# Mixture routing: first tokens from packed groups of four, statistics in two parts, normalising on GpSimd

## The diff under test

Statistics are taken of the first eight tiles (in the order of the chunks) without a wait, the inverse deviation is formed, then the same for the other 24. GpSimd normalises, into a buffer for each chunk, and multiplies the weights. ScalarE exponentiates straight from PSUM with the negated maximum as bias, eight instructions a chunk; the division by the sum of exponentials is left out, since the chosen weights are divided by their own sum. In place of transposing the mask, TensorE multiplies it by a matrix that adds four neighbouring tokens as 8, 4, 2, 1: 128 partitions x 512 groups. A group's key is 16 times its rank plus its bits; one pass of 16 rounds takes the first 128 groups, their bits are unpacked into 512 tokens, and a second pass takes the first 128 tokens. The loops over chunks are unrolled. The experts are as before.

The diff, cut to its core (buffers and semaphores that only follow from it are left out, and so are lines that are only removed from the functions shown above):

```diff
+    PACK = 4
+    PW = P // PACK
+    HALF = T // 2
...
+rows = sb("rows", [P, NC, GT, ROW], F32)
+hT = sb("hT", [P, 4, 2, KD, P], F32)
+ntop = sb("ntop", [P, 2, GT], F32)
+ex = sb("ex", [P, 2, GT, E], F32)
+mask = sb("mask", [P, 2, GT, E], F32)
+wraw = sb("wraw", [P, 2, GT, E], F32)
+keys = sb("keys", [P, HALF // PACK], F32)
+groups = sb("groups", [P, CAP], F32)
+near = sb("near", [P, CAP], F32)
+base = sb("base", [P, CAP], F32)
+lowest = sb("lowest", [P, CAP], F32)
+bits = sb("bits", [P, PACK, CAP], F32)
+rem = sb("rem", [P, PACK, CAP], F32)
+tokens = sb("tokens", [P, CAP, PACK], F32)
...
-ps_l = pb("ps_l", [P, 512], F32)
+ps_l = [pb(f"ps_l{i}", [P, 512], F32) for i in range(2)]
...
+pack_of, weight_of = route[:, 0:PW], route[:, PW:PW + HALF // PACK]
+half_of, slot_no = route[:, PW + HALF // PACK:PW + HALF // PACK + 1], route[:, PW + HALF // PACK + 1:PW + HALF // PACK + 2]
+def tile_of(n):
+    c, j = divmod(n, GT)
+    return GA * c + j // 2 + NT // 2 * (j % 2)
+PARTS = ((0, GT), (GT, NT))
...
-    sp.dma_start(keyval[:], keyval_dram).then_inc(landed, 16)
-    sp.dma_start(slot_no[:], slot_no_dram).then_inc(landed, 16)
+    sp.dma_start(route[:], route_dram).then_inc(landed, 16)
...
-    with sp.Fori(0, NC // 2) as i:
-        for par in range(2):
-            c = 2 * i + par
-            for half in range(2):
-                sp.wait_ge(w_ready, START + 2 * c + half + 1)
-                sp.dma_start(rows_dram[bass.ds((c * GA + NT // 2 * half) * P, GA * P), :].rearrange("(t p) r -> p t r", p=P),
-                             by_half(rows[:, par])[:, :, half, :]).then_inc(rows_out, 16)
+    for c in range(NC):
+        for half in range(2):
+            sp.wait_ge(rows_ready, START + 2 * c + half + 1)
+            at = (c * GA + NT // 2 * half) * P
+            sp.dma_start(rows_dram[at:at + GA * P, :].rearrange("(t p) r -> p t r", p=P),
+                         by_half(rows[:, c])[:, :, half, :]).then_inc(rows_out, 16)
...
+    def pack(c):
+        pe.wait_ge(mask_ready, START + c + 1)
         for a in range(GA):
+            at = PW * (GA * c + a)
+            mm = nc.tensor.matmul(ps_m[:, at:at + PW], mask[:, c % 2, 2 * a:2 * a + 2, :].rearrange("p h e -> p (h e)"), pack_of,
+                                  start=True, stop=True)
+        mm.then_inc(packed, 1)
+    pe.wait_ge(landed, START + 32)
+    for c in range(NC):
+        for a in range(GA):
+            to_features(c, a)
             if a >= 1:
                 logits(c, a - 1)
+            elif c >= 1:
+                logits(c - 1, GA - 1)
+            if a == GA - 2 and c >= 2:
+                pack(c - 2)
+    logits(NC - 1, GA - 1)
+    pack(NC - 2)
+    pack(NC - 1)
...
+    def root(i):
+        lo, hi = PARTS[i]
+        act.wait_ge(var_ready, START + i + 1)
+        nc.scalar.activation(rstd[:, 1, lo:hi], rstd[:, 0, lo:hi], ACT.Sqrt).then_inc(std_ready, 1)
...
     def exponentials(c):
-        act.wait_ge(diff_ready, START + c + 1)
-        nc.scalar.activation(ex[:], diff[:], ACT.Exp).then_inc(ex_ready, 1)
-    with act.Fori(0, NC // 2) as i:
+        act.wait_ge(ntop_ready, START + c + 1)
+        for j in range(GT):
+            ins = nc.scalar.activation(ex[:, c % 2, j, :], ps_l[c % 2][:, E * j:E * j + E], ACT.Exp, bias=ntop[:, c % 2, j:j + 1])
+        ins.then_inc(ex_ready, 1)
+    root(0)
+    for c in range(NC):
         for a in range(GA):
-            to_features(2 * i, a)
-        for a in range(GA):
-            if a == 2:
-                exponentials(2 * i)
-            to_features(2 * i + 1, a)
-        exponentials(2 * i + 1)
+            to_features(c, a)
+            if a == 1 and c == 0:
+                root(1)
+            if a == 1 and c >= 1:
+                exponentials(c - 1)
+    exponentials(NC - 1)
...
+    def normalize(c):
+        pool.wait_ge(ln_ready, START + (1 if c == 0 else 2))
+        for j in range(GT):
+            n = GT * c + j
+            ins = nc.gpsimd.tensor_scalar(rows[:, c, j, 0:D], x_res[:, tile_of(n), :], mv[:, n, 0:1], rstd[:, 2, n:n + 1],
+                                          ALU.subtract, ALU.mult)
+            if j % 2 == 1:
+                ins.then_inc(h_ready, 1)
+    def weights(c):
+        pool.wait_ge(w_ready, START + c + 1)
+        for half in range(2):
+            nc.gpsimd.tensor_tensor(by_half(rows[:, c])[:, :, half, D:ROW], by_half(wraw[:, c % 2])[:, :, half, :],
+                                    winv[:, c % 2].rearrange("p (a h) -> p a h", h=2)[:, :, half].unsqueeze(2).to_broadcast([P, GA, E]),
+                                    ALU.mult).then_inc(rows_ready, 1)
+    for c in range(NC):
+        normalize(c)
+        if c >= 2:
+            weights(c - 2)
+    weights(NC - 2)
+    weights(NC - 1)
...
+    step.begin(0)
+    def statistics(i):
+        lo, hi = PARTS[i]
+        for n in range(lo, hi):
+            step.done(nc.vector.bn_stats(stats[:, n, :], x_res[:, tile_of(n), :]))
+        step.wait()
+        for n in range(lo, hi):
+            step.done(nc.vector.bn_aggr(mv[:, n, :], stats[:, n, :]))
+        step.wait()
+        nc.vector.tensor_scalar(rstd[:, 0, lo:hi], mv[:, lo:hi, 1], LN_EPS, None, ALU.add).then_inc(var_ready, 1)
+    def inverse(i):
+        lo, hi = PARTS[i]
+        v.wait_ge(std_ready, START + i + 1)
+        nc.vector.reciprocal(rstd[:, 2, lo:hi], rstd[:, 1, lo:hi]).then_inc(ln_ready, 1)
+    def choose(c):
+        some = c % 2
         v.wait_ge(logit_psum, START + GA * c + GA)
+        logit = ps_l[some][:].rearrange("p (t e) -> p t e", e=E)
+        nc.vector.tensor_reduce(ntop[:, some], logit, AX.X, ALU.max, negate=True).then_inc(ntop_ready, 1)
+        v.wait_ge(ex_ready, START + c + 1)
+        for j in range(GT):
+            step.done(nc.vector.max(best[:, j, :], ex[:, some, j, :]))
         step.wait()
+        for j in range(GT):
+            step.done(nc.vector.match_replace(left[:, j, :], best[:, j, :], ex[:, some, j, :], -1.0))
         step.wait()
+        if c >= 2:
+            v.wait_ge(packed, START + c - 1)
+        nc.vector.tensor_scalar(mask[:, some], left[:], 0.0, None, ALU.is_lt).then_inc(mask_ready, 1)
+        if c >= 2:
+            v.wait_ge(rows_ready, START + 2 * (c - 1))
+        v.wait_ge(mask_ready, START + c + 1)
+        step.done(nc.vector.tensor_tensor(wraw[:, some], mask[:, some], ex[:, some], ALU.mult))
         step.wait()
+        step.done(nc.vector.tensor_reduce(wsum[:], wraw[:, some], AX.X, ALU.add))
         step.wait()
+        nc.vector.reciprocal(winv[:, some], wsum[:]).then_inc(w_ready, 1)
+    def first_of(dest, source, ready):
         for r in range(CAP // TOPK):
+            ins = nc.vector.max(dest[:, TOPK * r:TOPK * r + TOPK], source)
             if r == CAP // TOPK - 1:
+                ins.then_inc(ready, 1) if ready else step.done(ins)
+                break
             step.done(ins)
             step.wait()
+            step.done(nc.vector.match_replace(source, dest[:, TOPK * r:TOPK * r + TOPK], source, 0.0))
             step.wait()
+    statistics(0)
+    inverse(0)
+    statistics(1)
+    inverse(1)
+    for c in range(NC):
+        choose(c)
+    v.wait_ge(packed, START + NC)
+    v.wait_ge(landed, START + 32)
+    step.done(nc.vector.scalar_tensor_tensor(keys[:], ps_m[:], 0.0, weight_of, ALU.is_gt, ALU.mult))
+    step.wait()
+    step.done(nc.vector.tensor_tensor(keys[:], keys[:], ps_m[:], ALU.add))
+    step.wait()
+    first_of(groups, keys[:], None)
+    step.wait()
+    ROUND = 1.5 * 2.0 ** 27
+    step.done(nc.vector.tensor_scalar(near[:], groups[:], -7.5, ROUND, ALU.add, ALU.add))
+    step.wait()
+    step.done(nc.vector.tensor_scalar(base[:], near[:], -ROUND, None, ALU.add))
+    step.wait()
+    step.done(nc.vector.tensor_tensor(rem[:, 0, :], groups[:], base[:], ALU.subtract))
+    step.done(nc.vector.tensor_scalar(lowest[:], base[:], 0.25, half_of, ALU.mult, ALU.add))
+    step.wait()
+    for r in range(PACK):
+        bit = float(1 << (PACK - 1 - r))
+        step.done(nc.vector.tensor_scalar(bits[:, r, :], rem[:, r, :], bit, None, ALU.is_ge))
+        step.wait()
+        if r < PACK - 1:
+            step.done(nc.vector.scalar_tensor_tensor(rem[:, r + 1, :], bits[:, r, :], -bit, rem[:, r, :], ALU.mult, ALU.add))
+        step.done(nc.vector.scalar_tensor_tensor(tokens[:, :, r], lowest[:], -float(r), bits[:, r, :], ALU.add, ALU.mult))
+        step.wait()
+    first_of(first, tokens[:].rearrange("p g r -> p (g r)"), first_ready)
+    v.wait_ge(first_ready, START + 1)
+    v.wait_ge(firstT_psum, START + 1)
+    nc.vector.tensor_copy(firstT[:], ps_t[0][:, 0:P]).then_inc(firstT_ready, 1)
+    v.wait_ge(both_psum, START + 1)
+    step.done(nc.vector.tensor_copy(both[:], ps_t[1][0:E, 0:2 * CAP]))
+    step.wait()
+    first_of(picked, both[:], picked_ready)
...
-    token = np.arange(T).reshape(2, 1, T // 2) + np.zeros((1, E, 1), np.int64)
```

(151 more changed lines are left out.)

7 lines of the change are left out of this document (removed).

## What the kernel has to compute

```python
x = x + _L1_attn_a_ref(_layernorm(x), ...)
x = x + _L1_ffn_ref(_layernorm(x), ...)       # mixture 1
x = x + _L1_attn_b_ref(_layernorm(x), ...)    # state space
x = x + _L1_ffn_ref(_layernorm(x), ...)       # mixture 2

def _L1_ffn_ref(hidden_states, router_weight, gate_up_proj, down_proj):
    TOP_K = 8; CAPACITY = 128
    logits = x @ router_weight.T                      # 4096 x 64
    probs = jax.nn.softmax(logits, axis=-1)
    topw, topi = jax.lax.top_k(probs, K)
    topw = topw / jnp.sum(topw, axis=-1, keepdims=True)
    oh = jax.nn.one_hot(topi.reshape(-1), E, dtype=jnp.int32)
    pos = ...cumsum(oh, axis=0)... - 1                # place of a token in its expert's queue
    xe = zeros((E, C, H)).at[flat_e, pos].set(x_rep, mode='drop')   # beyond 128: dropped
    ... # experts (gate, up, silu, down), weighted sum
```

## Baseline

| what | before |
|---|---|
| time, median of 3 (lowest, highest), us | 4411.59 (4405.36, 4417.57) |
| profiled execution: time, span, us | 4404.12, 4402.3 |
| DVE (VectorE) busy over the span, us | 2415.8 (55%) |
| POOL (GpSimd) busy over the span, us | 1254.2 (28%) |

### Profiler output for the unedited kernel

One profiled execution on the slowest core, in us unless ns is written; L12 is line 12 of the kernel. 1 busy time (PEld: TensorE's weight loads), 2 busy tenths in 40 slices (PEclk: granted clock), 3 DMA queues, 4 the chain that ended last, 5 costly groups with the idle time before them and its releaser, 6 DMA issues. The chain is left out here.

```text
span 4402.3 us, 61331 instructions
## 1 busy us (share of the span) xinstructions
PE 3291.1 (75%) x20012; PEld 2103.1 (48%) x20012; DVE 2415.8 (55%) x5424; ACT 1613.4 (37%) x3268; POOL 1254.2 (28%) x1463
## 2 busy tenths in 40 slices
PE   5888889699879999989879899950560777862352
PEld 2344444478634444468734444440550655542352
DVE  3666667232267667632267767749225666668421
ACT  1454546233235556633235555620111322320110
POOL 5324231132312212132312212100772112210474
PEclk8899999899989999989979999965775788875676
DMA  4222221100133223000033313130773000021576
GB/s 122 58 45 59 48 55 31 42 0 0 30 74 66 59 52 66 16 0 0 10 74 71 66 40 71 31 114 28 179 153 103 0 1 0 0 91 48 118 161 179
DMA packets 249569, 260.13 MB, mean 59 GB/s; under 512 B 35056, under 2 KB 224624, under 8 KB 248688
## 3 DMA queue, kind: packets, MB, share of 16 engines
q1 hardware_dynamic: 223312, 216.99, 19.8%
q0 software_dynamic: 24576, 37.77, 4.8%
q10 hardware_dynamic: 1440, 2.36, 0.4%
HBM read 168.98 MB, written 86.84 MB: 58 GB/s over the span
## 5 line engine op out<-in xcount | busy, mean ns | idle before, releaser
L681 DVE TENSOR_REDUCE attn_m<-attn_ps_a 128x1 f32<-128x512 f32 (+3 forms) x1920 | 1109.8, 629 | 347.6 <-PE attn_ps_a L523 202.3
L611 ACT ACTIVATE attn_probs<-attn_ps_s 128x512 f32<-128x512 f32 (+2 forms) x1920 | 941.6, 561 | 403.5 <-PE attn_ps_s L455 324.6
L455 PE MATMUL attn_ps_s<-attn_qs,attn_ks 99*128 99x512 bf16 (+3 forms) x2304 | 696.6, 333 | 128.5 <-ACT attn_probs L611 68.9
L523 PE MATMUL attn_ps_a<-attn_ks,attn_qs 96*128 96x512 bf16 (+3 forms) x2304 | 728.2, 337 | 21.1 <-DVE attn_m L681 13.1
L414 POOL TENSOR_SCALAR_AFFINE_SELECT attn_probs<-attn_probs 128x512 f32<-128x512 f32 x384 | 248.1, 652 | 1065.0 <-ACT attn_probs L611 1061.5
L473 PE MATMUL attn_ps_o<-attn_probs,attn_v_aug 128*32 128x512 f32 (+3 forms) x4608 | 455.7, 514 | 4.4 <-POOL attn_probs L414 4.4
L455 PEld LDWEIGHTS attn_ps_s<-attn_qs,attn_ks 99*128 99x128 bf16 x2304 | 209.3, 98 | 481.4 <-ACT attn_probs L611 185.4
L526 PE MATMUL attn_ps_a<-causal_q,ident_b 128*128 128x128 bf16 x1536 | 316.3, 225 | 0.0
L523 PEld LDWEIGHTS attn_ps_a<-attn_ks,attn_qs 96*128 96x128 bf16 x2304 | 228.0, 99 | 150.7 <-DVE attn_m L681 55.5
L884 POOL TENSOR_TENSOR mlp_mid_lo<-mlp_whole,mlp_mid_hi 128x512 fp32r<-128x512 f32 x128 | 164.2, 1288 | 393.4 <-ACT mlp_mid_hi L901 393.4
L473 PEld LDWEIGHTS attn_ps_o<-attn_probs,attn_v_aug 128*32 128x32 f32 x4608 | 122.7, 111 | 246.1 <-issue 199.9
(11 more groups left out here) (278 smaller groups left out, 6388.2 us busy)
## 6 DMA issues: line engine op xcount, KB each, us to landing
stacks<-attn_cq SPq DMA_DIRECT2D x96, 384.0 KB, 2.4
attn_qs<-stacks SPq DMA_DIRECT2D x576, 64.0 KB, 3.4
attn_ks<-stacks SPq DMA_DIRECT2D x270, 128.0 KB, 4.1
moe1e_w_gu<-in_gate_up SPq DMA_DIRECT2D x64, 192.0 KB, 3.2
moe2e_w_gu<-in_gate_up SPq DMA_DIRECT2D x64, 192.0 KB, 3.3
moe_rows<-moe_rows SPq DMA_DIRECT2D x16, 640.0 KB, 4.0
moe_sums<-moe_zeros SPq DMA_DIRECT2D x2, 4224.0 KB, 16.3
moe_sums<-x_res SPq DMA_DIRECT2D x2, 4096.0 KB, 16.0
```

Source lines behind the costliest of these rows:

```text
L455: mm = nc.tensor.matmul(bank[:, w * i:w * i + w], ks[r][0:KALL, h, 128 * kt:128 * kt + 128], qs[r][0:KALL, c, h, q0 - 512 * c:q0 - 512 * c ...
L523: mm = nc.tensor.matmul(bank[:, w * i:w * i + w], qs[r][0:KSUM, qt // 4, h, 128 * (qt % 4):128 * (qt % 4) + 128], ks[r][0:KSUM, h, k0:k0 + w],
L611: nc.scalar.activation(to, of, ACT.Exp, scale=DH ** -0.5).then_inc(p_ready, 1)
L681: nc.vector.tensor_reduce(to, of, AX.X, ALU.max, negate=False).then_inc(mine(u), 1)
```

## On the chip

Run time went down by 2.5%.

The changed kernel takes 4301.07 us (median of four runs, 4292.65 to 4305.92); the kernel before, run beside it, takes 4411.1 us (4405.36 to 4417.57). The ratio is 0.9749, 95% interval 0.9732 to 0.9766: faster by 110 us.

A forecast was written before the change was run, and what follows sets the result against it. The path through VectorE ahead of the experts was taken as the bound in both mixture layers: 21 us from selection and 34.5 from start and chunks make 55.5 a layer, 111 for both, less 3: 4304 us, range 4287 to 4328.

The forecast's parts named there:

- The 3 us that the forecast took off for small exponentials and waits: Both mixture layers: 3 us taken off the 111 us gain, for eight small exponentials a chunk and waits between engines.
- Selection: Choosing the first tokens on VectorE in each mixture layer: two short passes make 52 us for 73, 21 us gained.
- The small steps: Some 17 small steps between and before the two selection passes in each mixture layer, about 5 us.
- Start: Head of each mixture layer: with eight tiles and no wait TensorE begins near 2896.5, set by the transfer; 15 us gained.
- Chunks: Four chunks before selection: TensorE sets the pace at 11.3 us each; selection starts 34.5 us earlier, the start's 15 included.
- GpSimd at 563 ns a tile: Normalising in the chunks of each mixture layer: GpSimd takes 563 ns a tile, 4.5 us a chunk.
- The way to the other side: GpSimd beside VectorE slowed from 0.56 to 3.5 us a tile, time about 4438 us; slower was given 0.02.

## Review

### Why the prediction was right, and where it was not

The forecast was 4304 us, range 4287 to 4328; measured were 4301.07. The cause of the gain is that the path to the start of the experts became shorter in three pieces in both mixture layers, in the first by 15.7 us (the start, up to TensorE's first transpose), 18.7 us (the four chunks) and 21.7 us (the selection of the first tokens). Together they are 56.1 us there and 55.2 in the second layer; the experts, whose code is the same, took back 5.2 of these 111.3 us in the profiled execution, and the medians differ by 110 us. The 3 us that the forecast took off for small exponentials and waits stand in no row of their own.

- Selection, forecast from 73 to 52 us, by MAX8 and its replacement at times on a straight line between 256 and 2,048 elements: MAX8 over 512 elements took 695 ns (forecast 690) and the replacement 676 (670). The small steps, forecast at 5 us, took 4.4 between the passes and 1.4 ahead of them, so the forecast's 52 is 51.4 from the first MAX8 on and 52.8 with the keys. With one pass over 2,048 keys put back the pass took 73.1 us again and the kernel 38 us more.
- Start, forecast 15 us, with TensorE beginning near 2896.5, set by the last load: it began at 2895.97, but set by GpSimd's first two tiles. That the time agrees is luck, since two errors cancel. The load comes earlier than forecast, 3.7 us into the layer and not 6.6, because the change also drops the 1 MB load of the keys; with one pass over 2,048 keys put back, and this load with it, TensorE did wait for the load, until 7.7 us in. And GpSimd's tiles take twice the time forecast: with them at 566 ns TensorE began 5.7 us into the layer, and with 1,232 ns at 6.8. With the statistics in one part and the wait for the loads put back, the kernel took 25 us more.
- Chunks, forecast 19.5 us (34.5 less the start's 15), with TensorE setting the pace at 11.3 us a chunk: from its first transpose to its last logits it took 45.2 us, 11.3 a chunk, and the choosing and packing behind it 9.2 (forecast 9). That TensorE sets the pace is borne out, since GpSimd at half its time gave only 3.3 us a layer. That the 11.3 agrees to the digit is luck: the forecast added busy times that overlap (29.1 + 16.2 us) and left out the packing of the first two chunks, which lies between the others' matmuls. In the trace a pair of tiles follows the one before in 2.45 us where nothing is waited for, 39.2 us for the 16 pairs; the two packings add 1.67 us each and the waits for GpSimd 3.0, and a stretch at a higher clock (0.93 from 2917 to 2921) takes back an estimated 1 us. Putting back VectorE's turns between two chunks normalised and two chosen, with its wait for the stores, cost 15.0 and 16.7 us a layer and 35 us in all.
- GpSimd at 563 ns a tile is the step that failed: it took 1,232 ns. The figure was that of the attention layers, the same instruction on the same shape, but with multiply and add; here it is subtract and multiply. Written as multiply and add it took 566 ns with VectorE as busy as before. So GpSimd needed 9.7 us for a chunk's tiles and 1.2 for its weights, 10.9, and not 4.5. The forecast survived because that is just under TensorE's 11.3, with little to spare: where the clock rose to 0.92 in one run, TensorE waited 0.9 us for each pair of tiles.
- That GpSimd normalises is not itself a cause: with normalising back on VectorE, ahead of the choosing, the kernel took 4303.72 us (ratio to before 0.9761, 0.9744 to 0.9777, against 0.9749, 0.9732 to 0.9766). What counts is that no chunk waits until another is chosen and stored.
- The way to the other side, GpSimd slowed to 3.5 us a tile by VectorE beside it, didn't come. The 1.23 us come from the pair of operations.

Put back one at a time, the selection costs 20.2 us a layer (mean of the two) and the start 10.6. The turns cost 15.8 against the kernel in which VectorE normalises ahead, and 13.0 against the changed kernel itself. That is 44 to 47 of 55.7 us; the remaining 9 to 12 weren't tried alone. The rows of the first layer name two candidates. The second choosing of a pair took VectorE 10.1 us before (2936.04 to 2946.16) and 7.4 us with the turns put back, where the division by the sum of exponentials, the weights' product and the keys are gone from it. And statistics that wait for the loads began 7.4 us into the layer before, and 3.7 us without the load of the keys.

### What to carry to other kernels

A repeated MAX8 and MATCH_REPLACE costs nearly rounds times elements (a MAX8 took 420, 695 and 2,295 ns for 256, 512 and 2,048): packing neighbours into one key, selecting groups and then members, pays as soon as two short passes and the unpacking are less than one long pass. When two engines take turns, look first for the order and the buffers that end the turns; moving the work to a third engine added nothing here once the order was right. A time read from one row holds for another instruction only with the same pair of operations, not just the same shape and engine. A sum that comes out right can still rest on two errors that cancel; the trace says which engine or load ended each wait.

### What the runs showed of the hardware that was not expected

- GpSimd's two-operation instruction on 128x256 f32 with two scalars per partition took 557 to 587 ns as multiply and add, and 1,208 ns at least as subtract and multiply; VectorE took 402 to 413 ns for the latter in the run where it normalised. The Trainium skill, "GPSIMD Engine Reference", section 4.1 "Engine selection", calls GpSimd's one-input elementwise work roughly line-rate beside VectorE. The trace comes near that for multiply and add (566 ns, 1.4 times VectorE's 405 for subtract and multiply) and doesn't agree for subtract and multiply (1,216 ns, 3.0 times).
- While GpSimd normalised, one of VectorE's products of mask and exponentials took 928 ns where the median of the eight is 693. Four of the eight ran beside GpSimd's tiles, and the four longest tiles of the changed kernel, 1,417 to 1,580 ns against a median of 1,216, are ones that overlap them. The Trainium skill, "SBUF — State Buffer", section "Who interferes with whom", says that a VectorE instruction with two SBUF inputs contends with a GpSimd instruction that reads SBUF. These rows agree with it, though no run isolated it; on the path it is worth well under a microsecond a layer.
- In the chunks the granted clock, over ten microseconds, was often at 0.50, the 1.2 GHz level, after a stage start in which TensorE had nothing to do for 8 to 23 us, and it rose for single stretches, to 0.92 in the run with the start put back. The two layers of one execution differed in it, and in that run the time from a layer's first instruction to its slots differed by 3.8 us in the same code (139.3 and 143.1).
